# Relative bias of an unmasked context attention: from TensorE products to VectorE additions out of one tile, with keys ahead of values and the low part made three batches ahead

### What does this kernel compute?

```python
def _L1_xattn_ref(x_q, x_kv, w_q, w_kv, w_proj, w_rel):   # 16 heads of 16 features
    q = heads(x_q @ w_q); k, v = heads of jnp.split(x_kv @ w_kv, 2, axis=-1)
    logits = jnp.einsum('bhqd,bhkd->bhqk', q, k) * SCALE
    rel = jnp.arange(Tq)[:, None] - jnp.arange(Tk)[None, :]
    bias = (rel[..., None] * w_rel[0]).transpose(2, 0, 1)[None]
    attn = jax.nn.softmax(logits + bias, axis=-1)
    out = jnp.einsum('bhqk,bhkd->bhqd', attn, v)
    return out.transpose(0, 2, 1, 3).reshape(B, Tq, EMBED_DIM) @ w_proj
```

### What was edited?

In the unmasked form alone, the relative bias, which is the same for all batches, is made once into a tile `bias` by TensorE and a VectorE copy. In each batch TensorE no longer adds it; VectorE adds the tile to the scores, half by half, writes the sum to `p` in SBUF, and takes the maximum from there, and ScalarE's exponential works on `p` in place. TensorE makes keys ahead of values. GpSimd makes the low part of batch b+3 in its batch b, ahead of the store, where it made that of b+2 at the head of its batch. The wait for `tailed` moves from ScalarE to VectorE. Three semaphores are added. The masked form keeps its instructions.

```diff
-    BANK = 30
+    BANK = 33
...
+        bias = None if masked else sb("bias", P, 4, M)
...
             def batch(b, j, ahead):
-                if ahead == 2:
+                if masked and ahead == 2:
                     low(b + 2, j)
                 pool.wait_ge(exped, START + b + 1)
                 pool.wait_ge(added, START + b)
                 nc.gpsimd.tensor_tensor(tail_part[j][:, :, :], v_tail[:, bass.ds(b, 1), :, :]
...
-                if ahead == 2:
+                if ahead >= 2:
                     pad(b + 2, j)
+                if not masked and ahead == 3:
+                    low(b + 3, 1 - j)
                 pool.wait_ge(turned, START + b + 1)
                 nc.gpsimd.tensor_copy(out[:, :, blk(b, S)], o_st[j][:, :, :]).then_inc(stored, 1)
...
+                low(2, 0)
+                with pool.Fori(0, B // 2 - 2) as r:
+                    for j in range(2):
+                        batch(2 * r + j, j, 3)
+                for n in range(4):
+                    batch(B - 4 + n, n % 2, 3 - n)
...
             def scores(b, j):
                 pe.wait_ge(k_ready, START + b + 1)
                 if masked:
                     pe.wait_ge(hid_in[j], of_parity(b, j, 64))
+                elif not isinstance(b, int) or b >= 1:
+                    pe.wait_ge(summed, START + 2 * b)
                 for c in range(KC):
                     for r in range(4):
                         rows = slice(r * S, (r + 1) * S)
-                        pe.matmul(banks[64 * c:64 * c + 64, r, 0:M],
-                                  q_pad[j][rows, c, :, :].rearrange("p h s -> p (h s)"), k_t[j][rows, c, :],
-                                  start=True, stop=False)
...
+                        ins = pe.matmul(banks[64 * c:64 * c + 64, r, 0:M],
+                                        q_pad[j][rows, c, :, :].rearrange("p h s -> p (h s)"), k_t[j][rows, c, :],
+                                        start=True, stop=not masked)
...
-                        else:
-                            row = slice(r * S, r * S + 2)
-                            ins = pe.matmul(to, rel[row, c, :, :].rearrange("p h s -> p (h s)"),
-                                            core.consts["key_at"][row, :], start=False, stop=True)
...
                 if masked and ahead >= 1:
                     values(b + 1, 1 - j)
-                elif ahead == 2:
-                    values(b + 2, j)
                 if ahead == 2:
                     keys(b + 2, j)
+                    if not masked:
+                        values(b + 2, j)
                 results(b, j)
 
+            if not masked:
+                for c in range(KC):
+                    for r in range(4):
+                        row = slice(r * S, r * S + 2)
+                        ins = pe.matmul(banks[64 * c:64 * c + 64, r, 0:M], rel[row, c, :, :].rearrange("p h s -> p (h s)"),
+                                        core.consts["key_at"][row, :], start=True, stop=True)
+                ins.then_inc(bias_made, 1)
+                pe.wait_ge(bias_ready, START + 1)
...
             def exps(b, j):
-                if not isinstance(b, int) or b >= 2:
+                if masked and (not isinstance(b, int) or b >= 2):
                     act.wait_ge(tailed, START + b - 1)
...
-                        ins = nc.scalar.activation(p[j][:, r, :], banks[:, r, 0:M], ACT.Exp, bias=neg[j][:, r:r + 1])
+                        ins = nc.scalar.activation(p[j][:, r, :], banks[:, r, 0:M] if masked else p[j][:, r, :], ACT.Exp,
+                                                   bias=neg[j][:, r:r + 1])
...
             def tops(b, j):
                 dve.wait_ge(scores_ready, START + b + 1)
+                if not masked and (not isinstance(b, int) or b >= 2):
+                    dve.wait_ge(tailed, START + b - 1)
+                    dve.wait_ge(p_turned, START + b - 1)
                 for h in range(2):
-                    nc.vector.tensor_reduce(neg[j][:, 2 * h:2 * h + 2], banks[:, 2 * h:2 * h + 2, 0:M], AX, ALU.max,
-                                            negate=True).then_inc(topped, 1)
+                    two_rows = slice(2 * h, 2 * h + 2)
+                    s = banks[:, two_rows, 0:M]
+                    if not masked:
+                        nc.vector.tensor_tensor(p[j][:, two_rows, :], s, bias[:, two_rows, :], ALU.add)\
+                          .then_inc(summed, 1)
+                        dve.wait_ge(summed, START + 2 * b + h + 1)
+                        s = p[j][:, two_rows, :]
+                    nc.vector.tensor_reduce(neg[j][:, two_rows], s, AX, ALU.max, negate=True).then_inc(topped, 1)
...
+            if not masked:
+                dve.wait_ge(bias_made, START + 1)
+                nc.vector.tensor_copy(bias[:, :, :], banks[:, 0:4, 0:M]).then_inc(bias_ready, 1)
```

More of the change, by code:

```diff
@@ L1094, in cross_attention @@
         o_st = two("o_st", P, KC, S)
-        (block, loaded0, loaded1, hid0, hid1, tails_in, filled, padded, k_made, v_made, k_ready, v_ready, scores_ready,
-         topped, exped, p_turned, pt_act, pt_dve, result_ready, tailed, added, inverted, owned, turned, stored, highs, lows, w_highs, w_lows, passed) = \
+        (block, loaded0, loaded1, hid0, hid1, bias_made, bias_ready, summed, tails_in, filled, padded, k_made, v_made, k_ready,
+         v_ready, scores_ready, topped, exped, p_turned, pt_act, pt_dve, result_ready, tailed, added, inverted, owned, turned, stored, highs, lows, w_highs, w_lows, passed) = \
             mem.enter_context(phase(
-                core, "loaded0", "loaded1", "hid0", "hid1", "tails_in", "filled", "padded", "k_made", "v_made",
+                core, "loaded0", "loaded1", "hid0", "hid1", "bias_made", "bias_ready", "summed", "tails_in", "filled", "padded", "k_made", "v_made",
                 "k_ready", "v_ready", "scores_ready", "topped", "exped", "p_turned", "pt_act", "pt_dve",
@@ L1179, in _ @@
             pool.wait_ge(tails_in, START + 64)
-            loop(pool, batch)
+            if masked:
+                loop(pool, batch)
+            else:
+                low(2, 0)
[4 more added lines that the diff above has]
+                    batch(B - 4 + n, n % 2, 3 - n)
             pool.wait_ge(stored, START + B)
@@ L1221, in scores @@
                         rows = slice(r * S, (r + 1) * S)
-                        pe.matmul(banks[64 * c:64 * c + 64, r, 0:M],
-                                  q_pad[j][rows, c, :, :].rearrange("p h s -> p (h s)"), k_t[j][rows, c, :],
-                                  start=True, stop=False)
[L1225 to L1228, removed]
-                            row = slice(r * S, r * S + 1)
-                            ins = pe.matmul(to, core.consts["ones"][row, 0:64], hid[j][row, :], start=False, stop=True)
-                        else:
-                            row = slice(r * S, r * S + 2)
-                            ins = pe.matmul(to, rel[row, c, :, :].rearrange("p h s -> p (h s)"),
-                                            core.consts["key_at"][row, :], start=False, stop=True)
+                        ins = pe.matmul(banks[64 * c:64 * c + 64, r, 0:M],
+                                        q_pad[j][rows, c, :, :].rearrange("p h s -> p (h s)"), k_t[j][rows, c, :],
+                                        start=True, stop=not masked)
+                if masked:
+                    for c in range(KC):
+                        for r in range(4):
+                            row = slice(r * S, r * S + 1)
+                            ins = pe.matmul(banks[64 * c:64 * c + 64, r, 0:M], core.consts["ones"][row, 0:64],
+                                            hid[j][row, :], start=False, stop=True)
                 ins.then_inc(scores_ready, 1)
```

### What does the profiler show before the change?

How to read it: one execution, slowest core, us unless ns; L and a number is a source line. 1 busy time by engine, 2 the same in 40 slices (tenths; PEclk the granted TensorE clock), 3 DMA queues, 4 the chain that set the end, 5 groups by cost and what they waited for, 6 DMA issues and landing times. The chain is left out here.

```text
span 3643.8 us, 101641 instructions
## 1 busy us (share of the span) xinstructions
PE 3074.4 (84%) x42002; PEld 2127.7 (58%) x42002; DVE 1978.7 (54%) x3616; ACT 1243.4 (34%) x2356; POOL 470.1 (13%) x737
## 2 busy tenths in 40 slices
PE   6779999885699997898877768859897978877998
PEld 3367774334388875777744445534544557755776
DVE  3556666745455553555536678462303543337998
ACT  2346553120244543445423410320312332222332
POOL 2233430000000002333213310010000000000000
PEclk8889999985799998999998978879998989988999
DMA  2032213201211102111100012410002410002222
GB/s 70 3 74 50 53 39 128 82 16 18 55 39 46 58 12 59 40 40 39 33 8 14 2 63 66 130 57 9 24 0 73 146 54 2 2 2 81 78 77 74
DMA packets 115790, 174.61 MB, mean 48 GB/s; under 512 B 18802, under 2 KB 86962, under 8 KB 109106
## 3 DMA queue, kind: packets, MB, share of 16 engines
q1 hardware_dynamic: 115540, 170.94, 15.5%
HBM read 164.13 MB, written 4.68 MB: 46 GB/s over the span
## 5 line engine op out<-in xcount | busy, mean ns | idle before, releaser
L117 PE MATMUL banks<-x_high,w_high 128*128 128x512 f32 x800 | 318.2, 398 | 31.4 <-DVEq L1995 18.2
L117 PE MATMUL banks<-x_low,w_high 128*128 128x512 f32 x800 | 315.9, 395 | 0.0
L117 PE MATMUL banks<-x_high,w_low 128*128 128x512 f32 x800 | 315.3, 394 | 0.0
L272 POOL TENSOR_TENSOR diag<-sb_ident,rstd 128x512 f32<-128x512 f32 x68 | 70.7, 1039 | 1893.3 <-DVE rstd L309 1893.3
L1293 ACT ACTIVATE p<-banks,neg 128x257 f32<-128x257 f32 x512 | 201.1, 477 | 154.1 <-DVE neg L1344 154.0
L232 ACT ACTIVATE sq<-cen 128x1024 f32<-128x1024 f32 x68 | 71.9, 1057 | 425.6 <-DVE cen L279 425.6
L1338 DVE COPY k_t<-banks 128x514 f32<-128x514 f32 x128 | 88.8, 694 | 200.7 <-PE banks L117 200.7
L108 DVE TENSOR_TENSOR h_low<-h,h_high 128x512 fp32r<-128x512 f32 x200 | 137.1, 689 | 110.2 <-ACT h L1921 109.4
L117 PEld LDWEIGHTS banks<-x_high,w_high 128*128 128x128 f32 x800 | 152.7, 191 | 74.1 <-DVEq L1995 11.9
L1344 DVE TENSOR_REDUCE neg<-banks 128x2 f32<-128x514 f32 x256 | 165.4, 688 | 53.3 <-PE banks L1233 26.7
L117 PE MATMUL banks<-h_high,w_high 128*128 128x512 f32 x400 | 164.8, 412 | 16.3 <-DVE h_low L108 12.1
(11 more groups left out here) (419 smaller groups left out, 6795.7 us busy)
## 6 DMA issues: line engine op xcount, KB each, us to landing
gate<-scratch_gates SPq DMA_DIRECT2D x34, 1024.0 KB, 4.7
ctx<-in_ctx_t SPq DMA_DIRECT2D x128, 257.0 KB, 2.7
rows<-in_ctx SPq DMA_DIRECT2D x32, 1024.0 KB
w<-in_L_ffn_w SPq DMA_DIRECT2D x16, 512.0 KB, 5.3
q<-in_L_ffn_up_weights SPq DMA_DIRECT2D x7, 1024.0 KB, 4.8
q<-in_L_ffn_down_weights SPq DMA_DIRECT2D x7, 1024.0 KB, 4.7
w<-in_L_ffn_Wgu SPq DMA_DIRECT2D x18, 256.0 KB, 2.7
v_tail<-scratch_tails SPq DMA_DIRECT2D x8, 544.0 KB, 9.9
```

The source lines that it names most:

```text
L117: ins = pe.matmul(to, w, x, start=(n == 0), stop=(n == last))
L272: nc.gpsimd.tensor_tensor(diag[:, t % 2, :, :], bcast(core.ident[:, :], 4), bcast(rstd[:, 4 * t:4 * t + 4], P, 2), ALU.mult).then_inc(diag ...
```

### How fast was the old version?

| | |
|---|---|
| time, median of 3 runs | 3638.97 us (3627.22 to 3644.99) |
| profiled execution, its time / its span | 3645.95 us / 3643.8 us |
| mean granted TensorE clock | 0.91 |
| busy: TensorE products / VectorE / ScalarE / GpSimd | 84% / 54% / 34% / 13% of the span |

### What did the forecast say?

It took the loop results, v_tok copy, high part, low part, products to bound the unmasked stage; only GpSimd's order gains, 0.22 us times 61 batches, 13 us, giving 3625 us, range 3605 to 3645.

### Faster or slower?

Change in run time: -0.41%.

The changed kernel takes 3626.21 us (median of 20 runs, 3618.49 to 3629.52) against 3640.03 us (3627.22 to 3651.57, 20 runs) for the kernel before. The ratio is 0.9959, with a 95% interval of 0.9950 to 0.9967: 12 to 18 us faster, 0.4%.

A forecast was written before the change was run, and what follows sets the result against it.

The forecast's parts named there:

- What closes the batch: Unmasked context attention: results of b-1, v_tok copy, high part, output store, low part, then TensorE; batches every 6.56 us.
- The bias products are not on the path: TensorE, per batch: 16 bias products of 376 ns, some 0.5 us, run inside its wait; without them it waits longer.
- The size: GpSimd's order, low part ahead of the output store: 0.22 us per batch, times 61 batches, 13 us.
- VectorE has room: VectorE, per batch: two 128x514 additions at 0.69 us end exponentials about 1.4 us later, which just fits before the next results.
- strongest counter-case: Additions, reductions and exponentials become the longer loop, 0.3 us per batch beyond today's, ending at 3658 us; slower given 0.14.
- The bias tile at the start: Start of the unmasked stage: the bias tile is made once, while TensorE waits for the stage's first data.

### Why was the prediction right?

The measured cause of the gain is GpSimd's order: its low part of the context no longer stands behind its copy of the finished batch into the output (the store). With that order alone in the old kernel the time fell from 3641.97 to 3627.65 us, ratio 0.9962 (0.9948 to 0.9975); the whole change gave 0.9959 (0.9950 to 0.9967). With the rest of the change and the old order the time was 3646.19 us, ratio 1.0010 (1.0001 to 1.0019). The bias additions and the key order earned nothing here. A gain of 0.4% is also what the prediction held likeliest (within 0.5%, 0.48).

Point by point, as the prediction put it:

- **What closes the batch.** It said that the results of one batch release ScalarE's `v_tok` copy, then come the high part, the low part, the products, and the next results. This was right. In the changed kernel TensorE still waits for the low part in every batch (32.8 us in 47 batches). When the high part alone was moved out from behind `v_tok`, that wait disappeared, the batch fell from 6.29 to 5.87 us, as a mean over the stage, and the kernel to 3598.94 us.
- **The bias products are not on the path.** It said that TensorE without them would only wait longer. With bias and key order changed and GpSimd's order left, its wait for the low part rose from 0.39 to 0.95 us per batch, and the period stayed at 6.5 us (6.49 and 6.53).
- **The size.** It took 0.22 us per batch for the store that stood ahead of the low part, 13 us over 61 batches. In the middle of the stage, 1430 to 1770 us, a batch fell from 6.58 us (6.56 in the prediction's reading) to 6.34 us, 0.24 us. The trace shows where it comes from: the low part starts 0.08 us after the high part ends, where it started 0.25 and 0.41 us after it in turn, 0.33 us on average. Over the 61 steps ahead of the last two this is 14.6 us. The last two batches, which the prediction did not treat, take 2 us longer (9.5 against 7.5), so the stage gains 12.7 us. That the forecast of 3625 us met 3626.21 us within 1.2 us is partly luck: these two errors nearly cancel, and single runs of the kernel before lie between 3627 and 3652 us.
- **VectorE has room.** It estimated 0.69 us for an addition of 128x514, and exponentials 1.4 us later that still end ahead of the results. An addition took 687 ns, and the exponentials ended 0.51 us ahead of the results' end instead of 1.8 us (1506.94 against 1508.76 before), so 1.3 us later by that measure. This is why its strongest counter-case, VectorE's list as the longer loop and 3658 us, did not come. In the middle of the stage VectorE still waits 56.8 / 48 = 1.2 us per batch for the results, and its 80 us of extra busy time cost nothing there. In the last two batches it may have: in each of three pairs of kernels the one with the bias on VectorE takes 0.8 to 2.0 us longer for them (8.8 against 7.5 with the old order, 9.5 against 8.7 with the new one, 9.5 against 7.5 with the high part early too). The key order differs in these pairs as well, so the cause is not shown.
- **The bias tile at the start** is hidden, as it said: TensorE waits 5.6 us there for GpSimd's memset of `v_tok`, where it waited 10.4 us before. The division of the first batch starts 1.8 us later in the whole program (1418.4 against 1416.6), but 1.7 us of that were there before the tile is made: the first products of the stage's preparation (L1032) start at 1390.2 against 1388.5 us.

On the reading of such a trace, the Trainium skill, page "Perfetto Trace Analysis", section "Optimization Strategy", says to find the gaps on the engine that matters, ask which instruction ends them, and make that dependency start sooner or complete faster. This case's trace agrees: the gap was ended by GpSimd's low part, and moving that forward by 0.25 us on average gave the gain, while less work on TensorE itself gave none: its wait grew by 0.56 us (0.39 to 0.95) instead.

What kept the gain small is in the same loop: the low part was put three batches ahead, but the high part that it reads was not, so it could not start before `v_tok` was copied. In GpSimd's list the low part of b+3 ahead of the store of batch b is the old place, the head of batch b+1, with one store passed over. GpSimd's waiting shows it, first the one before from 1450 to 1750 us, then the one after:

```profile
POOL o L1169 <- DVE o_st L1362: 206.8, 46, 4.5
```

```profile
POOL ctx_low L1156 <- ACT ctx_high L1327: 209.0, 48, 4.4
```

GpSimd waits about as long as before, 4.35 us per batch against 4.50. Only the instruction that it waits with has changed, from the store to the low part.

### What carries over to other kernels?

When a producer is moved ahead, look at what its own input waits for: here the low part moved three batches ahead on paper and 0.25 us in time, and moving its input as well gave another 27 us (3626.21 to 3598.94). Taking work off the engine that waits was worth nothing while the wait stayed: the same bias and key move gained nothing in the old loop, and 0.18 us per batch, 11 us in the stage, once the high part was early too. Price each part of a mixed change by which wait it shortens, and then test the parts apart.

### What did the runs show of the hardware?

An exponential of 128x257 took 504 ns with `p` in SBUF as its input and 477 ns with PSUM as its input; VectorE's maximum over 128x514 took 689 ns from SBUF and 688 ns from PSUM. The Trainium skill, page "VectorE: DVE Perf Modes", section "Specifications", says that VectorE sits closer to SBUF and ScalarE closer to PSUM. The exponential agrees in direction, by 27 ns; the maximum shows no difference. Neither limited the batch here: in the changed kernel the exponentials ended 0.51 us ahead of the results, and VectorE waited 1.2 us per batch for them.

With the high part moved early too, the next thing that TensorE waited for was not the longer softmax on VectorE and ScalarE, but the copy of the transposed weights, which frees the PSUM banks that the keys are written to: 0.30 us of waiting per batch.
